# Layer 3 of the text tile with w2 stationary: high and low columns side by side, added by VectorE, transposed back

## The chip, the cores and the metric

The kernel runs on one core of one Trainium2 chip. The metric is the device time of one execution in microseconds. Three runs of the kernel before gave 350.98, 351.73 and 352.17 us (median 351.73). One further execution, 350.79 us long, was profiled; every row below is of that one. The engines are named as in the profile: PE (matmul), PEld (the PE's weight loads), DVE (VectorE), ACT (ScalarE), POOL (GpSimd) and SP (SyncE, which here issues DMAs).

## The reference

For each of 8 batches, a 3x256x256 image becomes one 256x256 map of edges: a weighted grey sum, two 3x3 filters, half the sum of their absolute values. 77 rows of text of 256 features are put beneath it, which gives 333 tokens of 256 features. Then comes a mixer with a residual, and then a feed-forward net with a residual, each on a layer norm of its input:

```python
h = concat([edges(x), txt], axis=1)                    # 333 x 256
h = h + mixer(layernorm(h))                            # norm, 3-tap filter, tanh/sigmoid gates, a scan over tokens
n = layernorm(h)
f = relu(s0 * (concat([n, -n]) @ sign(k0))) * 2        # 256+256 -> 1024
f = relu(s1 * (f @ sign(k1))) * 2                      # 1024 -> 1024
h = h + s2 * (f @ sign(k2))                            # 1024 -> 256
```

`sign(k)` has +1 where the boolean is true and -1 elsewhere. The change touches the last product alone, and of its 333 rows the 77 of the text.

## The kernel before

All work is done per batch. Within a batch a tensor has either tokens or features on the 128 partitions. The tokens form three tiles: two of 128 (the image rows, even and odd) and the text tile of 77. The 256 features form two halves, `NF = 2`, and the 1024 hidden units eight blocks of 128, `NH = 8`, worked on in four pairs.

The feed-forward net runs in f16. Activations are split into a high f16 part and a low f16 part (the rest), so that each product is two matmuls into one sum; the weights are plus or minus one, or a power of two, and need one part. Layers 1 and 2 (`both`, L990 to L992) hold a 128x128 block of weights in the array and move the 333 token columns of the high part and then of the low part. Their results lie with hidden units on the partitions. For each pair of blocks ACT writes the high part (`hidden_high`, L463) and DVE the low part (`hidden_low`, L737). For layer 1 these are `r0h` and `r0l`, for layer 2 `r1h` and `r1l`.

Layer 3 turns this round: the activations are the stationary operand and `w2` moves with its 256 columns, so the result lies with tokens on the partitions, as the residual and the store need it. Token tile `t`, block `k` and part (high, low) make one matmul (L1035). The tiles 0 and 1 share bank 0 of the PSUM tensor `LAYER3 = Q[1]`, the text tile is in bank 1. Each tile has an early share, blocks 0 to 5, and a late share, blocks 6 and 7, which need the last pair of layer 2.

The five engines run programs written out by hand, tied by semaphores. Each wait stands on one engine's queue, and what is behind it there waits too. A step `b` does the feed-forward net of batch `b`, the mixer of batch `b+1` and the image of batch `b+2`. Seven steps do so (the seventh has no image any more), and an eighth does the net of the last batch with `layer3_last` (L1047). On the PE a step is: layer 1, with the transposes of norm1 before its last pair; layer 2, with the mixer's matmuls in between; then the tail that is changed (L1070 to L1078):

```python
layer3(b, range(2), early)               # tokens, blocks 0..5: 24 matmuls
transposes(norm2, norm2_ok, n, pe_t2)    # six, L917
layer3(b, range(2, NT), early)           # text, blocks 0..5: 12 matmuls
wait(pe, r1l_ok, b, NPAIR)               # the last low part of layer 2
layer3(b, range(NT), late)               # tokens 8, text 4
```

On ACT the step ends with norm2 of the next batch (`normalize2`, L420, after DVE's `nmr2`, L721), the last `r1h`, `x2_high` (L459, the high part of the next layer 1's input) and norm1 of the batch after that (`normalize`, L414). On DVE it ends with the last `r1l`, `x2_low` (L732) and `finish` (L749 for the tokens, L753 for the text), which adds the residual h1 and hands the output to SP's stores. Layer 1 of the next step writes its second pair over `Q[1]` and waits for both halves of `finish` (L1004). DVE also carries the 16 filter taps of the image (L579), and POOL only the two inverse square roots of a step (L363, L367).

Of the kernel before, what the change touches and what calls it, by code (L numbers as in the profile page):

```python
# [14 lines left out]
ALU = mybir.AluOpType  # L15
# [5 lines left out]
P = 128  # L21
# [36 lines left out]
def early_fusion_kernel(nc, x, txt, row_pack, col_pack, w_pack, Wso, Wout, k0, k1, k2, out):  # L58
# [7 lines left out]
    NT = 3  # L66
# [6 lines left out]
    with ExitStack() as ctx:  # L73
        def sb(name, shape, dt=F32):
            return ctx.enter_context(nc.sbuf_tensor(name, shape, dt))
# [4 lines left out]
        def sig(name, per_batch, unit=1, start=0):  # L80
            return Signal(sem(name), per_batch, unit, start)
# [92 lines left out]
        x2l = sb("x2l", [P, NF, SW], F16)  # L174
        r0h = sb("r0h", [P, NH, SW], F16)
        r0l = sb("r0l", [P, NH, SW], F16)
        r1h = sb("r1h", [P, NH, SW], F16)
        r1l = sb("r1l", [P, NH, SW], F16)
        outb = sb("outb", [P, NT, D])


# [85 lines left out]
        pe_f1 = sig("pe_f1", NPAIR)  # L267
        pe_f2 = sig("pe_f2", NPAIR)
        pe_f3 = sig("pe_f3", 2)

        def wait(eng, signal, batch, k):
            eng.wait_ge(signal.sem, signal.at(batch, k))
# [107 lines left out]
        def _(act):  # L380
# [75 lines left out]
            def x2_high(n):  # L456
                for f in range(NF):
                    wait(act, pe_t2, n, f + 1)
                    act_fn(x2h[:, f, 0:S], A[:, f, 0:S], ACT.Copy).then_inc(x2h_ok.sem, 1)  # L459

            def hidden_high(n, q, src, produced, dst, done):
                wait(act, produced, n, q + 1)
                act_fn(dst[:, 2 * q:2 * q + 2, 0:S], src[:, :, 0:S], ACT.Relu).then_inc(done.sem, 1)  # L463
# [7 lines left out]
            def step(b, par, mixer=True, tokens=True):  # L471
                n, t, other = b + 1, b + 2, 1 - par
                h0_high(b, 0)
                h0_high(b, 1)
                if tokens:
                    gray_first(t, par)
                h0_high(b, 2)
                if mixer:
                    to_feature_major(n, 0)
                    middle_tap(n, 0)  # L480
                h0_high(b, 3)
                if mixer:
                    to_feature_major(n, 1)
                    middle_tap(n, 1)
                if tokens:
                    edge_first(t, par, 0, edge_init.sem, edge[0])
                    edge_first(t, par, 1, edge_init.sem, edge[1])
                h1_high(b, 0)
                if mixer:
                    gate_state(n)  # L490
                    gate_u(n)
                    gate_g(n)
                h1_high(b, 1)
                if tokens:
                    edge_fold(t)
                h1_high(b, 2)
                if mixer:
                    normalize2(n, other)
                h1_high(b, 3)
                if mixer:  # L500
                    x2_high(n)
                if tokens:
                    normalize(t, par)

# [49 lines left out]
        def _(dve):  # L554
# [188 lines left out]
            def h1_low(n, q):  # L743
                hidden_low(n, q, LAYER2[q], r1h_ok, r1h, r1l, r1l_ok)

            def finish(n, par):
                wait_before(dve, st_out, n)
                wait(dve, pe_f3, n, 1)
                V.scalar_tensor_tensor(outb[:, 0:2].rearrange("p t w -> p (t w)"), LAYER3[:, 0, 0:2 * D],  # L749
                                       s_all[:, 1:2], h1[:, par, 0:2].rearrange("p t w -> p (t w)"),  # L750
                                       ALU.mult, ALU.add).then_inc(fin.sem, 1)
                wait(dve, pe_f3, n, 2)
                V.scalar_tensor_tensor(outb[0:TXT, 2], LAYER3[0:TXT, 1, 0:D], s_all[0:TXT, 1:2],  # L753
                                       h1[0:TXT, par, 2], ALU.mult, ALU.add).then_inc(fin.sem, 1)
# [10 lines left out]
            def step(b, par, mixer=True, tokens=True):  # L765
                n, t, other = b + 1, b + 2, 1 - par
                h0_low(b, 0)
                h0_low(b, 1)
                h0_low(b, 2)
                if tokens:  # L770
                    gray_green(t, par)
                    gray_blue(t, par)
                if mixer:
                    mix_before(n, 0)
                    mix_after(n, 0)
                h0_low(b, 3)
                if mixer:
                    mix_before(n, 1)
                    mix_after(n, 1)
                if tokens:  # L780
                    edges(t, par, 0, 2)
                h1_low(b, 0)
                if tokens:
                    edges(t, par, 2, 3)
                if mixer:
                    scan_states(n)
                if tokens:
                    edges(t, par, 3, 15)
                h1_low(b, 1)
                if tokens:  # L790
                    edges(t, par, 15, 16)
                if mixer:
                    blend(n)
                if tokens:
                    tokens_done(t)
                    norm1_stats(t)
                    moments(t, ln1, st1, sum1, dif1, sq1, mom1)
                    norm1_variances(t, D)
                h1_low(b, 2)
                if mixer:  # L800
                    residual(n, other)
                    norm2_stats(n, other)
                    moments(n, ln2, st2, sum2, dif2, sq2, mom2)
                    norm2_variance(n, D)
                if tokens:
                    norm1_bias(t, par)
                    residual_bias(t, par)
                if mixer:
                    norm2_bias(n)
                if tokens:  # L810
                    norm1_residual(t)
                h1_low(b, 3)
                if mixer:
                    x2_low(n)
                if mixer:
                    finish(b, par)
                else:
                    finish_last(b, par)
# [89 lines left out]
        def _(pe):  # L908
# [116 lines left out]
                                        k == 0, k == NH - 1)  # L1025
                last.then_inc(pe_f2.sem, 1)

            def layer3(n, tiles, ks):

                for t in tiles:  # L1030
                    rows = P if t < 2 else TXT
                    dst = LAYER3[0:rows, t // 2, (t % 2) * D:(t % 2 + 1) * D]
                    for k in ks:
                        for part, r1 in enumerate((r1h, r1l)):
                            last = mm(dst, r1[:, k, t * P:t * P + rows], w2[:, k],  # L1035
                                      start=(k == 0 and part == 0 and t != 1), stop=(k == NH - 1 and part == 1),
                                      skip_group_check=True)
                    if t > 0 and ks[-1] == NH - 1:
                        last.then_inc(pe_f3.sem, 1)

            def layer3_last(n, ks):

                for t in range(NT):
                    rows = P if t < 2 else TXT
                    for k in ks:
                        for part, r1 in enumerate((r1h, r1l)):
                            last = mm(LAST3[t][0:rows], r1[:, k, t * P:t * P + rows], w2[:, k],  # L1047
                                      start=(k == 0 and part == 0), stop=(k == NH - 1 and part == 1))
                    if ks[-1] == NH - 1:
                        last.then_inc(last_f3, 1)  # L1050

            def step(b, mixer=True):
                n = b + 1
                for q in range(NPAIR - 1):
                    layer1(b, q)
                if mixer:
                    transposes(norm, norm_ok, n, pe_t1)
                layer1(b, NPAIR - 1)
                layer2(b, 0)
                if mixer:  # L1060
                    state_inputs(n)
                    u_inputs(n)
                    g_inputs(n)
                    state_output(n)
                layer2(b, 1)
                layer2(b, 2)
                if mixer:
                    mixer_output(n)
                layer2(b, 3)
                early, late = range(0, NH - 2), range(NH - 2, NH)  # L1070
                pe.wait_ge(w_ready[2], 1)
                wait(pe, r1l_ok, b, NPAIR - 1)
                if mixer:
                    layer3(b, range(2), early)
                    transposes(norm2, norm2_ok, n, pe_t2)
                    layer3(b, range(2, NT), early)
                    wait(pe, r1l_ok, b, NPAIR)
                    layer3(b, range(NT), late)  # L1078
                else:
                    layer3_last(b, early)  # L1080
                    wait(pe, r1l_ok, b, NPAIR)
                    layer3_last(b, late)
# [75 lines left out]
```

## Time and profile before

| | |
|---|---|
| runs | 350.98, 351.73, 352.17 us |
| profiled execution | 350.79 us |
| its span, first to last instruction | 349.0 us |
| PE busy | 340.4 us |
| DVE busy | 273.5 us |
| ACT busy | 162.8 us |
| layer 3 (L1035), 336 matmuls in seven steps | 273 ns mean of one |

A matmul's duration in the profile holds its way through the array, in which the next one already runs. What a matmul costs in a row of others is the distance from its start to the next start. The timelines give starts, so these distances are read there. "Idle before" tells how long the engine had nothing to run, and what ended that.

### The profile page before, as it was taken

The numbers are of one execution on the slowest core, as the hardware profiler recorded it, in microseconds if no ns is written. First come the engines' busy times: TensorE is split into PE (matmuls) and PEld (weight loads), VectorE is DVE, ScalarE is ACT, GpSimd is POOL, SyncE is SP. The second block draws the span as 40 slices with busy tenths as digits, with TensorE's granted clock in tenths as the row PEclk, the third lists the DMA queues.
The fourth block names the chain that finished last, engine by engine and source line by source line (L and its number), as shares of the span: only waits on it lengthen the run. The fifth ranks groups of instructions, "written<-read, shape, count | busy, mean of one in ns | idle before, by whom it ended". The sixth has DMA issues, their size and how long they took to land.

```text
span 349.0 us, 6183 instructions
## 1 busy us (share of the span) xinstructions
PE 340.4 (98%) x2244; PEld 246.1 (71%) x2244; DVE 273.5 (78%) x597; ACT 162.8 (47%) x296; POOL 24.1 (7%) x35
## 2 busy tenths in 40 slices
PE   6999899999999999999999999999999999999996
PEld 5884765678667876678667876678667876678665
DVE  3989799986999779986999779986999773445212
ACT  4656896207823475207823475217822465033110
POOL 4020200020000200020000200020000200000000
PEclk9999999999999999999999999999999999999999
DMA  7912003001210013001300014001100010001001
GB/s 204 333 26 77 0 24 108 2 1 50 80 42 1 0 63 107 0 0 48 91 29 0 0 62 107 0 0 49 30 0 0 0 39 3 0 0 41 2 0 39
DMA packets 11447, 14.45 MB, mean 41 GB/s; under 512 B 2148, under 2 KB 7208, under 8 KB 11432
## 3 DMA queue, kind: packets, MB, share of 16 engines
q1 hardware_dynamic: 11344, 14.17, 13.3%
q8 instruction: 9, 0.15, 0.2%
q10 hardware_dynamic: 88, 0.08, 0.1%
q14 instruction: 6, 0.05, 0.0%
HBM read 9.96 MB, written 2.73 MB: 36 GB/s over the span
## 4 chain that ended last, share of the span: by engine, by line
PE 92%; DVE 5%; DMA 1%; issue 0%; ACT 0%; POOL 0%; DVEq 0%; SPq 0%
PE psQ L991 25%; PE psQ L992 25%; PE psQ L1035 11%; PE psB L984 6%; PE psA L943 5%; PE psB L943 4%; PE psQ L936 4%; PE psA L917 3%; PE psB L950 2%; PE psA L975 2%; PE psB L954 1%; PE psB L991 1%; PE psB L992 1%; DMA rows_all<-in_row_pack_dram 1%; PE psQ L1047 1%; DVE w L879 1%
## 5 line engine op out<-in xcount | busy, mean ns | idle before, releaser
L991 PE MATMUL psQ<-r0h,w 128*128 128x333 f16 x512 | 145.7, 304 | 0.0
L992 PE MATMUL psQ<-r0l,w 128*128 128x333 f16 x512 | 145.7, 304 | 0.0
L991 PEld LDWEIGHTS psQ<-r0h,w 128*128 128x128 f16 x512 | 49.5, 97 | 26.4 <-issue 3.7
L992 PEld LDWEIGHTS psQ<-r0l,w 128*128 128x128 f16 x512 | 49.5, 97 | 23.0
L579 DVE SCALAR_TENSOR_TENSOR edge<-gray,taps,edge 128x512 f32<-128x512 f32 x96 | 65.6, 744 | 0.2
L463 ACT ACTIVATE r1h<-psQ 128x666 f16<-128x666 f32 x32 | 23.1, 723 | 68.8 <-PE psQ L992 68.8
L737 DVE SCALAR_TENSOR_TENSOR r1l<-psQ,r1h 128x666 f16<-128x666 f32 x32 | 27.2, 849 | 33.3 <-ACT r1h L463 33.3
L1035 PE MATMUL psQ<-w,r1h 128*128 128x256 f16 (+1 forms) x168 | 37.5, 273 | 0.0
L1035 PE MATMUL psQ<-w,r1l 128*128 128x256 f16 (+1 forms) x168 | 37.5, 273 | 0.0
L420 ACT ACTIVATE norm<-h,nmr,rs 128x256 f32<-128x256 f32 x21 | 11.1, 590 | 51.7 <-DVE nmr L721 51.7
L363 POOL TENSOR_TENSOR rs<-var,neg_half 128x3 f32<-128x3 f32 x16 | 13.6, 864 | 219.2 <-DVE var L637 219.2
L737 DVE SCALAR_TENSOR_TENSOR r0l<-psQ,r0h 128x666 f16<-128x666 f32 x24 | 20.3, 851 | 10.3 <-ACT r0h L463 10.3
L991 PE MATMUL psQ<-x2h,w 128*128 128x333 f16 x96 | 27.6, 305 | 0.5 <-DVE x2l L732 0.5
L992 PE MATMUL psQ<-x2l,w 128*128 128x333 f16 x96 | 27.6, 304 | 0.0
L463 ACT ACTIVATE r0h<-psQ 128x666 f16<-128x666 f32 x24 | 17.2, 720 | 15.1 <-PE psQ L992 15.1
L984 PE MATMUL psB<-w_out,zT 128*128 128x256 f32 (+1 forms) x96 | 22.3, 380 | 0.4 <-DVE zT L699 0.4
L943 PE MATMUL psA<-mixT,w_in 128*128 128x333 f32 x64 | 20.1, 456 | 0.0
L984 PEld LDWEIGHTS psB<-w_out,zT 128*128 128x128 f32 (+1 forms) x96 | 16.9, 180 | 4.5 <-DVE zT L699 1.5
L1035 PEld LDWEIGHTS psQ<-w,r1h 128*128 128x128 f16 (+1 forms) x168 | 17.5, 104 | 2.1
L1035 PEld LDWEIGHTS psQ<-w,r1l 128*128 128x128 f16 (+1 forms) x168 | 17.5, 104 | 1.4
L943 PE MATMUL psB<-mixT,w_in 128*128 128x333 f32 x56 | 16.8, 443 | 0.0
L943 PEld LDWEIGHTS psA<-mixT,w_in 128*128 128x128 f32 x64 | 11.5, 189 | 6.2 <-issue 1.9
(126 smaller groups left out, 498.8 us busy)
## 6 DMA issues: line engine op xcount, KB each, us to landing
img<-in_x_dram SPq DMA_DIRECT2D x7, 768.0 KB, 4.6
out_dram<-outb SPq DMA_DIRECT2D x7, 256.0 KB
gray<-gray SPq DMA_DIRECT2D x12, 112.0 KB, 2.1
k_raw<-in_L_ffn_k_dram SPq DMA_DIRECT2D x1, 1024.0 KB, 9.8
img<-in_x_dram SPq DMA_DIRECT2D x3, 256.0 KB, 4.7
w_in<-in_w_pack_dram SPq DMA_DIRECT2D x1, 704.0 KB, 7.6
h<-in_txt_dram SPq DMA_DIRECT2D x8, 77.0 KB
out_dram<-outb SPq DMA_DIRECT2D x7, 77.0 KB
```

Of the source, the lines that this page charges most:

```text
L363: nc.gpsimd.tensor_tensor(rs1[:, form], var1[:, form], neg_half[:], ALU.pow).then_inc(pow1.sem, 1)
L420: act_fn(norm2[:, t], h1[:, par, t], ACT.Identity, scale=rs2[:, t:t + 1], bias=nmr2[:, t:t + 1]).then_inc(norm2_ok.sem, 1)
L463: act_fn(dst[:, 2 * q:2 * q + 2, 0:S], src[:, :, 0:S], ACT.Relu).then_inc(done.sem, 1)
L579: V.scalar_tensor_tensor(edge[c][:], gray[:, par, dy:dy + 2, dx:dx + D], taps[:, tap:tap + 1], edge[c][:], ALU.mult, ALU.add).then_inc(edg ...
L737: V.scalar_tensor_tensor(dst[:, 2 * q:2 * q + 2, 0:S], src[:, :, 0:S], 0.0, high[:, 2 * q:2 * q + 2, 0:S], ALU.max, ALU.subtract).then_inc ...
L917: last = nc.tensor.transpose(A[:, f, t * P:t * P + rows], src[0:rows, t, f * P:(f + 1) * P], ident[0:rows, 0:rows])
L936: last = mm(Q[n][:, c, out_slot * D:(out_slot + 1) * D], m, gray[:, n, 1 + in_slot, dx:dx + D], start=(dx == 0 and in_slot == 0), stop=(dx ...
L943: last = mm(dst, w[:, k, f * P:(f + 1) * P], mixT[:, k], start=(k == 0), stop=(k == NF - 1))
L984: last = mm(Bk[0:rows, t // 2, (t % 2) * D:(t % 2 + 1) * D], lhs, w_out[:, k], start=(k == 0 and t != 1), stop=(k == NF - 1), skip_group_c ...
L991: mm(dst, lhs, high[:, k, 0:S], start=first, stop=False)
L992: return mm(dst, lhs, low[:, k, 0:S], start=False, stop=last)
L1035: last = mm(dst, r1[:, k, t * P:t * P + rows], w2[:, k], start=(k == 0 and part == 0 and t != 1), stop=(k == NH - 1 and part == 1), skip_g ...
```

## The change

In the seven steps with a mixer, the text tile of layer 3 is turned back to the manner of layers 1 and 2: a 128x128 block of `w2` is stationary, and the 77 high and the 77 low text columns move side by side, 154 in one matmul. For this `r1h` and `r1l` become halves of one tensor. Two feature halves by eight blocks are again 16 matmuls. The high and the low sums lie in separate columns of bank 1, with features on the partitions. ACT copies the low sums to SBUF (`text_low_half`, after `x2_high` and ahead of norm1), DVE adds the high sums to them (`sum_text`, after `x2_low` and ahead of `finish`), and the PE transposes the two feature halves back into bank 1 (`text_to_tokens`), from where `finish` takes them as before. In the late share the text now comes ahead of the tokens, so that the eight token matmuls stand between the last text matmul and the transposes.

```diff
-        r1h = sb("r1h", [P, NH, SW], F16)
-        r1l = sb("r1l", [P, NH, SW], F16)
+        r1 = sb("r1", [P, 2, NH, SW], F16)
+        r1h, r1l = r1[:, 0], r1[:, 1]
+        textT = sb("textT", [P, NF, TXT])
+        textL = sb("textL", [P, NF, TXT])
...
+            def text_low_half(n):
+                wait(act, pe_text, n, 1)
+                halves = LAYER3[:, 1].rearrange("p (f w) -> p f w", f=NF)
+                act_fn(textL[:], halves[:, :, TXT:2 * TXT], ACT.Copy).then_inc(text_lo.sem, 1)
...
                     x2_high(n)
+                    text_low_half(b)
                 if tokens:
                     normalize(t, par)
...
+            def sum_text(n):
+                halves = LAYER3[:, 1].rearrange("p (f w) -> p f w", f=NF)
+                wait(dve, text_lo, n, 1)
+                V.tensor_tensor(textT[:], halves[:, :, 0:TXT], textL[:], ALU.add).then_inc(text_sum.sem, 1)
...
                     x2_low(n)
                 if mixer:
+                    sum_text(b)
                     finish(b, par)
...
-            def layer3(n, tiles, ks):
+            def layer3(n, ks):
...
+            def layer3_text(n, ks):
+                for f in range(NF):
+                    dst = LAYER3[:, 1, f * D:f * D + 2 * TXT]
+                    for k in ks:
+                        last = mm(dst, w2[:, k, f * P:(f + 1) * P], r1[:, :, k, 2 * P:S],
+                                  start=(k == 0 and f == 0), stop=(k == NH - 1), skip_group_check=True)
+                if ks[-1] == NH - 1:
+                    last.then_inc(pe_text.sem, 1)
+
+            def text_to_tokens(n):
+                wait(pe, text_sum, n, 1)
+                for f in range(NF):
+                    last = nc.tensor.transpose(LAYER3[0:TXT, 1, f * P:(f + 1) * P], textT[:, f], ident)
+                last.then_inc(pe_f3.sem, 1)
...
-                    layer3(b, range(2), early)
+                    layer3(b, early)
                     transposes(norm2, norm2_ok, n, pe_t2)
-                    layer3(b, range(2, NT), early)
+                    layer3_text(b, early)
                     wait(pe, r1l_ok, b, NPAIR)
-                    layer3(b, range(NT), late)
+                    layer3_text(b, late)
+                    layer3(b, late)
+                    text_to_tokens(b)
```

## Rows read from the trace of the kernel before

**Rows 1.** Head of the page: span, busy time of each engine

```profile
span 349.0 us, 6183 instructions
PE 340.4 (98%) x2244; PEld 246.1 (71%) x2244; DVE 273.5 (78%) x597; ACT 162.8 (47%) x296; POOL 24.1 (7%) x35
```

**Rows 2.** Waits of PE, 44 to 350 us: who for whom, total, times, longest

```profile
PE psQ L991 <- DVE x2l L732: 0.5, 1, 0.5
```

**Rows 3.** DVE in one stretch: its length, busy time, clock, DMA share, GB/s

```profile
126.74:156.10 29.36, 28.71 (x63) 1.00 0.13 36
```

**Rows 4.** Timeline of DVE, third step: start, duration, instruction, idle before

```profile
126.74 0.85 DVE L737 SCALAR_TENSOR_TENSOR r0l<-psB,r0h 128x666 f16<-128x666 f32 x1 [0.28 <-ACT r0h L463]
...
156.87 0.16 DVE L721 SCALAR_TENSOR_TENSOR nmr<-mom,rs 128x3 f32<-128x3 f32 x1 [0.75 <-POOL rs L367]
...
159.29 0.85 DVE L737 SCALAR_TENSOR_TENSOR r1l<-psQ,r1h 128x666 f16<-128x666 f32 x1 [1.04 <-ACT r1h L463]
160.06 0.91 DVE L732 TENSOR_TENSOR x2l<-psA,x2h 128x333 f16<-128x333 f32 x2
161.29 0.75 DVE L749 SCALAR_TENSOR_TENSOR outb<-psQ,s_all,h 128x512 f32<-128x512 f32 x1 [0.32 <-PE psQ L1035]
```

**Rows 5.** Timeline of ACT, third step's tail

```profile
157.07 1.58 ACT L420 ACTIVATE norm<-h,nmr,rs 128x256 f32<-128x256 f32 x3 [7.65 <-DVE nmr L721]
158.56 0.70 ACT L463 ACTIVATE r1h<-psQ 128x666 f16<-128x666 f32 x1
159.16 0.77 ACT L459 ACTIVATE x2h<-psA 128x333 f16<-128x333 f32 x2
159.82 1.58 ACT L414 ACTIVATE norm<-h,nmr,rs 128x256 f32<-128x256 f32 x3
162.86 0.73 ACT L463 ACTIVATE r0h<-psQ 128x666 f16<-128x666 f32 x1 [1.46 <-PE psQ L992]
```

**Rows 6.** Timeline of PE, third step's tail

```profile
158.24 0.82 PE L917 MATMUL psA<-identw,norm 128*128 128x128 f32 x6
158.90 0.27 PE L1035 MATMUL psQ<-w,r1h 128*77 128x256 f16 x1
...
160.21 0.28 PE L1035 MATMUL psQ<-w,r1h 128*128 128x256 f16 x1
...
161.53 0.30 PE L991 MATMUL psQ<-x2h,w 128*128 128x333 f16 x1
161.67 0.30 PE L992 MATMUL psQ<-x2l,w 128*128 128x333 f16 x1
```

**Rows 7.** Timeline of PE's weight loads at the start of the late share

```profile
160.20 0.10 PEld L1035 LDWEIGHTS psQ<-w,r1h 128*128 128x128 f16 x1
160.22 0.10 PEld L1035 LDWEIGHTS psQ<-w,r1l 128*128 128x128 f16 x1
```

**Rows 8.** Chain of waits, first step: start, time without the overlap, instructions

```profile
77.42 2.62 PE psQ L1035 x24
...
86.78 0.57 PE psA L917 x6
```

**Rows 9.** Groups by line and shape: count, busy us, mean ns, idle before

```profile
L991 PEld LDWEIGHTS psQ<-r0h,w 128*128 128x128 f16 x512 | 49.5, 97 | 26.4 <-issue 3.7
L732 DVE TENSOR_TENSOR x2l<-psA,x2h 128x333 f16<-128x333 f32 x16 | 7.3, 498 | 2.0 <-ACT x2h L459 2.0
L429 ACT ACTIVATE hT<-psA,cols 128x77 f32<-128x77 f32 x16 | 6.5, 409 | 0.0
L459 ACT ACTIVATE x2h<-psA 128x333 f16<-128x333 f32 x16 | 6.2, 438 | 2.8 <-PE psA L917 2.8
L753 DVE SCALAR_TENSOR_TENSOR outb<-psQ,s_all,h 77x256 f32<-77x256 f32 x7 | 3.3, 471 | 0.0
L525 ACT ACTIVATE gray<-psQ 128x256 f32<-128x256 f32 x2 | 0.6, 371 | 0.0
```

**Rows 10.** Timelines of DVE and PE, seventh step's tail

```profile
314.03 0.85 DVE L737 SCALAR_TENSOR_TENSOR r1l<-psQ,r1h 128x666 f16<-128x666 f32 x1 [2.26 <-ACT r1h L463]
316.06 0.92 DVE L732 TENSOR_TENSOR x2l<-psA,x2h 128x333 f16<-128x333 f32 x2 [1.18 <-ACT x2h L459]
...
315.45 0.27 PE L1035 MATMUL psQ<-w,r1h 128*77 128x256 f16 x1
...
318.07 0.30 PE L991 MATMUL psQ<-x2h,w 128*128 128x333 f16 x1
```

More of the change, by code:

```diff
@@ L269, in early_fusion_kernel @@
         pe_f3 = sig("pe_f3", 2)
+        pe_text = sig("pe_text", 1)
+        text_lo = sig("text_lo", 1)
+        text_sum = sig("text_sum", 1)
         def wait(eng, signal, batch, k):
@@ L1026, in layer2 @@
                 last.then_inc(pe_f2.sem, 1)
-            def layer3(n, tiles, ks):
-                for t in tiles:
-                    rows = P if t < 2 else TXT
-                    dst = LAYER3[0:rows, t // 2, (t % 2) * D:(t % 2 + 1) * D]
+            def layer3(n, ks):
+                for t in range(2):
+                    dst = LAYER3[:, 0, t * D:(t + 1) * D]
                     for k in ks:
-                        for part, r1 in enumerate((r1h, r1l)):
-                            last = mm(dst, r1[:, k, t * P:t * P + rows], w2[:, k],
+                        for part, r1x in enumerate((r1h, r1l)):
+                            last = mm(dst, r1x[:, k, t * P:(t + 1) * P], w2[:, k],
                                       start=(k == 0 and part == 0 and t != 1), stop=(k == NH - 1 and part == 1),
                                       skip_group_check=True)
-                    if t > 0 and ks[-1] == NH - 1:
-                        last.then_inc(pe_f3.sem, 1)
+                if ks[-1] == NH - 1:
[6 more added lines that the diff above has]
+                                  start=(k == 0 and f == 0), stop=(k == NH - 1), skip_group_check=True)
+                if ks[-1] == NH - 1:
+                    last.then_inc(pe_text.sem, 1)
[3 more added lines that the diff above has]
+                    last = nc.tensor.transpose(LAYER3[0:TXT, 1, f * P:(f + 1) * P], textT[:, f], ident)
+                last.then_inc(pe_f3.sem, 1)
             def layer3_last(n, ks):
@@ L1045, in layer3_last @@
                     for k in ks:
-                        for part, r1 in enumerate((r1h, r1l)):
-                            last = mm(LAST3[t][0:rows], r1[:, k, t * P:t * P + rows], w2[:, k],
+                        for part, r1x in enumerate((r1h, r1l)):
+                            last = mm(LAST3[t][0:rows], r1x[:, k, t * P:t * P + rows], w2[:, k],
                                       start=(k == 0 and part == 0), stop=(k == NH - 1 and part == 1))
```

## The prediction, made before the changed kernel ran

> **What bounds the kernel now.** I read the page's head first [rows 1]: the PE is busy for 340.4 of 349.0 us, DVE for 78%. The table of waits, restricted to the PE from 44 us on, then names one wait of 0.5 us in the whole loop [rows 2]. Read alone, these two say: the PE is the bound, and every column taken off it is time won. The timelines around the change say something else, so I went through one step's tail (the third step, 155.6 to 161.6 us), engine by engine.
>
> DVE [rows 3, 4]: from the third low half of layer 1 at 126.74 until 156.10 it is busy for 28.71 of 29.36 us. Its next waits are 0.75 us for POOL's power and 1.04 us for ACT. ACT [rows 5] can begin norm2 only at 157.07, after DVE's `nmr2` at 156.87, and needs 1.58 us for its three tiles, up to 158.65; r1h of the fourth pair follows at once (158.56 + 0.70 = 159.26), then DVE's r1l (159.29 + 0.85 = 160.14). PE [rows 6]: the early text matmuls begin at 158.90, and twelve of them at 0.109 us (24 took 2.62 us, [rows 8]) end at 160.21, exactly where the late ones begin. That looks like an uninterrupted engine. But the first late weight load stands at 160.20 [rows 7], which is 0.06 after r1l's end, while a load that waits for nothing begins with the matmul before it, as the next one does (160.22, beside the matmul of 160.21); this one could have begun at 160.10. So the PE and the chain DVE, POOL, ACT, DVE arrive together, with about 0.01 us between them. That chain hangs on the beginning of the same step (r0h of layer 1's third pair), not on the PE's work since. What the PE saves before 160.21 becomes a wait for r1l; only what lies between r1l and the next step's layer 1, now 161.53 − 160.21 = 1.32 us, sets the loop's period.
>
> **The change, part by part.**
> *Early text, 12 matmuls.* One took 0.109 us for 256 columns [rows 8], that is 0.107 at 2.4 GHz plus 0.002. For 154 columns the same gives 0.067. No row has an f16 matmul that narrow. The nearest are the fp32 transposes: six in 0.57 us [rows 8], four of them 128 wide; put at 0.109 each (fp32 columns of twice the bytes, an assumption), they leave 0.067 for each 78-wide one, whose weights of 128 columns were loaded between. The upper bound is the weight load's own 97 ns [rows 9]; I take 0.067, for loads overlap. It saves 12 × 0.042 = 0.50 us per step. In six steps this ends as a wait: the late part still begins at 160.21.
> *Late text, 4 matmuls,* now ahead of the tokens: 160.21 + 4 × 0.067 = 160.48.
> *Late tokens, 8 matmuls,* unchanged: 160.48 + 8 × 0.109 = 161.35.
> *The hand-over.* The last text matmul starts at 160.41. After a 333-column matmul ACT begins 0.34 us after its start (layer 1's eighth matmul starts at 161.53 + 7 × 0.142 = 162.52, r0h at 162.86, [rows 5, 6]), of which 0.139 are its columns; so 0.20 + 0.064 = 0.265 here, and the low-half copy starts at 160.68 (ACT is free since 159.16 + 0.77 = 159.93). Its price: Copy out of PSUM took 438 ns for 333 elements and 371 for 256 [rows 9], 0.87 per element, so 0.28 us for 154, end 160.96. DVE is free of x2l at 160.06 + 0.91 = 160.97 [rows 4], so neither waits for the other; with the 0.03 seen between r1h and r1l the sum starts at 161.00. The nearest TENSOR_TENSOR from PSUM took 498 ns for 333 elements [rows 9]; the two finishing operations (0.75 for 512, 0.471 for 256) give 1.09 ns per element, hence 0.30 for 154, end 161.30. With the 0.06 that r1l took to reach the PE: 161.36. The PE's tokens end at 161.35. The new wait thus costs 0.01, with no reserve: what comes later here is paid in full. The cover is the eight token matmuls; without it the wait would be 0.88.
> Bounds of the hand-over: zero at best (ready before 161.35); at worst the nearest rows as they stand, 409 ns for an ACTIVATE of 128x77 out of PSUM and 471 for DVE's 77x256 [rows 9], 0.13 + 0.17 = 0.30 more per step. I take the derived values, as Copy and TENSOR_TENSOR are the rows of the same kind.
> *Two transposes.* 2 × 0.109 = 0.22, plus a weight load that can't be fetched ahead of the wait. For that: the six transposes at 158.24 took 0.66 instead of 0.57; their third tile was ready at 158.65 + 0.06 = 158.71, 0.03 after its turn, which leaves 0.06 for the exposed load. Bounds 0 and 0.14. Next layer 1: 161.36 + 0.06 + 0.22 = 161.64 against 161.53: **+0.11 us** in each of six steps.
> *The seventh step* has no token work for DVE: r1l ended at 314.03 + 0.85 = 314.88 [rows 10], long before the late part (315.45 + 12 × 0.109 = 316.76). Here the PE is the bound. Early text ends at 316.25, late text at 316.52, tokens at 317.39; copy 316.72 to 317.00, x2l until 316.98, sum 317.03 to 317.33, at the PE 317.39; transposes until 317.67, against 318.07: **−0.40 us**.
> *Queued behind the new waits.* Behind ACT's wait: norm1's three tiles (1.58 us), moved from 159.82 to 160.96, ending near 162.5; r0h of the next step comes at 162.97 and the transposes of norm1 only after three more pairs, so 0.4 us of cover remain. SP's text load waits for the same norm1, one step ahead of its use. Behind DVE's wait: the finish. The token half can start 0.31 after its last matmul (161.24), at 161.55, and ends at 162.30; the text half follows until 162.69. Layer 1's second pair, which writes over those banks, waits for them at 161.64 + 1.14 = 162.78 and 163.06: 0.4 and 0.3 us of cover. SP's stores leave 0.3 us later and nothing in the step stands behind them. The last step, L1047, only has a renamed variable.
> *Sum:* 6 × 0.11 − 0.40 = +0.26 us. The profiled execution took 350.79 us, with a span of 349.0; the median of the runs shown is 351.73, 0.94 higher. Differences carry over: 351.73 + 0.26 = 352.0 us.
>
> **The rivals.**
> *A, the early saving counts (faster).* If what r1l waits for were itself ahead once the PE is ahead, each step would gain what the seventh does: 7 × 0.40 = 2.8, time 348.9. For it: the page's 98% and the missing wait [rows 1, 2]. Against it: the load at 160.20 and DVE's 28.71 of 29.36 us [rows 3, 7].
> *B, the hand-over takes the place of the gain (slower).* One mechanism: the PE stands before the transposes while ACT's copy and DVE's sum run. It decides from 161.35 on, and each 0.1 us costs 0.7 over seven steps. At the worst rows above, 7 × 0.30 = 2.1 more, time 354.1. For it: the two engines' ends and the PE's tokens meet within 0.01, and the derived prices stand below every neighbouring row. Against it: both derivations use rows of the same operation.
> The Trainium skill, "ScalarE: Activation LUTs", section "Rules for kernel authors", budgets about 0.3 us per ACTIVATE (with a pointer bias) and 0.83 ns per element: 0.43 us here, by which the time would be about 353.1; its slope agrees with the 0.87 above, its fixed part does not agree with the 438 ns of a copy of 333.
> *C, narrow matmuls bound by their weight loads (slower).* At 0.097 us each, six steps read 160.21 + 0.39 + 0.87 + 0.28 = 161.75 (+0.22), the seventh 318.15 (+0.08): +1.4, time 353.1. For it: the load's 97 ns. Against it: the 78-wide transposes at 0.067.
> The Trainium skill, "TensorE: Matmul & The Clock Gate", section "Back-to-back issue gap", gives 81 ns per load-and-matmul pair at 128 columns and 131 at 512, so as an estimate some 84 ns at 154, and 352.6 us for the sum; but its line runs through 98 ns at 256 columns, where this trace has 109.
>
> **How the numbers follow.** Forecast 0.55 (its own range 351.4 to 352.8), A 0.13, B 0.20, C 0.12. A measurement of this kernel tells 0.3% (1.06 us) from no change. A is faster. Of the forecast's chance 0.47 lie within, 0.05 above, 0.03 below. B is slower with 0.17, within with 0.03; C 0.08 and 0.04. Together: faster 0.16, same 0.54, slower 0.30. Range: B's worst end above; below, a little past halfway to A: 350.3 to 354.1.
>
> **What would show it.** In the profile after, the first late text matmul should still stand 0.06 after r1l's end, with some 0.5 us of PE idle before it that now has r1l as its name; text matmuls 0.067 apart; low-half copy 0.28, sum 0.30; the first transpose within 0.1 us of the last token matmul's end; the period from one step's layer 1 to the next 39.1 (161.53 to 318.07 are four) + 0.1. A period that falls by 0.2 or more refutes the reading of r1l as the gate, and with it the forecast; an idle PE of 0.2 us or more before the transposes is B; text matmuls of 0.08 or more apart are C.

## The result, and the profile after

The changed kernel took 353.40 us (median of 22 runs) against 351.92 us for the kernel before in the same sessions: a ratio of 1.0044, with a 95% interval of 1.0026 to 1.0061. It is slower, by 0.4%. The forecast was 352.0 us, +0.26 us, with "same" as the likeliest outcome (0.54) and "slower" at 0.30; the measured time lies inside the range of 350.3 to 354.1 us.

Two medians of this kernel are a blunt tool: executions of one and the same kernel fall into groups of times some 1.4 us apart, and the median before lies in the gap between two of them (its middle times are 351.73 and 352.10). In the two profiled executions the difference arises ahead of the loop, which begins at 44.00 us before and at 45.59 us after: in the one after, the PE had stood idle for 2.35 us up to 8.40 us (1.65 us before) and was then granted a clock of 0.50 (1.2 GHz) from 9 to 11 us, against 1.00 (2.4 GHz) before. That is no part of the change: in experiment 3, which leaves the PE's program of the kernel before as it is, the loop begins at 45.55 us too, and in experiment 7, built on the changed kernel, at 44.40. So below I compare the *loop*, from the first layer 1 matmul of step 1 to that of step 8. It was 274.07 us before and is 275.12 us after: **+1.05 us**. The lowest times, 350.70 and 351.66, differ by 0.96. Here are the rows of the two loops, before and after: length, busy time of PE, PEld, DVE, ACT and POOL with the number of instructions, granted clock, DMA share, GB/s.

```profile
44.00:318.07 274.07, 274.07 (x1848) 195.46 (x1849) 229.21 (x490) 129.87 (x240) 15.94 (x19) 1.00 0.10 30
45.59:320.71 275.12, 273.05 (x1863) 192.37 (x1864) 231.41 (x497) 131.97 (x247) 15.94 (x19) 1.00 0.09 30
```

Next the views that answer to rows 1 and 2: the head of the page after, and its table of waits of the PE from 45 us on.

```profile
span 351.6 us, 6225 instructions
PE 340.3 (97%) x2258; PEld 243.6 (69%) x2258; DVE 275.9 (78%) x604; ACT 164.9 (47%) x303; POOL 24.1 (7%) x35
...
PE psQ L1064 <- DVE r L749: 2.0, 6, 0.3
PE psQ L1010 <- DVE x2l L744: 0.5, 1, 0.5
```

A wait for r1l (written `r` now) has appeared, in six of the seven steps, where [rows 2] had none. Note the head: the PE's busy time is that of [rows 1] to 0.1 us, though 3.1 us of matmuls net were meant to go (7 × (0.67 − 0.22)). In the loop alone it fell by 1.02 us (274.07 to 273.05); the start at the lower clock added most of that again. And even the loop's busy time doesn't show what was saved, as it counts the way of the last matmul through the array: of the 0.49 us per step found below it leaves 0.33 as idle.

The second view is the third step's tail, the timelines of PE, PEld, ACT and DVE, in answer to [rows 4 to 7].

```profile
161.07 0.98 PE L1064 MATMUL psQ<-r,w 128*128 128x154 f16 x12
162.38 0.44 PE L1064 MATMUL psQ<-r,w 128*128 128x154 f16 x4 [0.33 <-DVE r L749]
162.66 1.03 PE L1053 MATMUL psQ<-w,r 128*128 128x256 f16 x8
163.56 0.45 PE L1073 MATMUL psQ<-identw,textT 128*77 128x128 f32 x2
163.85 0.30 PE L1010 MATMUL psQ<-x2h,w 128*128 128x333 f16 x1
...
162.37 0.25 PEld L1064 LDWEIGHTS psQ<-r,w 128*128 128x128 f16 x4 [0.52 <-DVE r L749]
...
162.86 0.30 ACT L470 ACTIVATE textL<-psQ 128x154 f32<-128x154 f32 x1 [0.76 <-PE psQ L1064]
163.06 1.57 ACT L419 ACTIVATE norm<-h,nmr,rs 128x256 f32<-128x256 f32 x3
...
161.47 0.85 DVE L749 SCALAR_TENSOR_TENSOR r<-psQ,r 128x666 f16<-128x666 f32 x1 [1.04 <-ACT r L474]
162.24 0.91 DVE L744 TENSOR_TENSOR x2l<-psA,x2h 128x333 f16<-128x333 f32 x2
163.19 0.32 DVE L762 TENSOR_TENSOR textT<-psQ,textL 128x154 f32<-128x154 f32 x1
163.74 0.75 DVE L767 SCALAR_TENSOR_TENSOR outb<-psQ,s_all,h 128x512 f32<-128x512 f32 x1 [0.23 <-PE psQ L1053]
```

The twelve early text matmuls begin at 161.07 and end at 161.88 by the distance of 0.068. r1l ends at 161.47 + 0.85 = 162.32, the late load stands at 162.37. The PE stood for 0.49 us: the 0.50 that the early text saved. From the late part to the next layer 1 it is now 163.85 − 162.38 = 1.47 us, against 1.32 in [rows 6].

The third view is the same place in the second step, PE and PEld.

```profile
123.11 1.03 PE L1053 MATMUL psQ<-w,r 128*128 128x256 f16 x8
124.02 0.44 PE L1073 MATMUL psQ<-identw,textT 128*77 128x128 f32 x2
124.52 0.31 PE L1010 MATMUL psQ<-x2h,w 128*128 128x333 f16 x1
...
124.01 0.21 PEld L1073 LDWEIGHTS psQ<-identw,textT 128*77 128x77 f32 x2
124.52 0.10 PEld L1010 LDWEIGHTS psQ<-x2h,w 128*128 128x128 f16 x1 [0.29 <-issue]
```

From the first transpose to the next layer 1 it is 0.50 us here, and 0.29 in the third step. The load of layer 1 waits for nothing that the profile shows ("issue"). The PE's loop holds two steps, and behind the second, fourth and sixth stands its branch; after the sixth it isn't taken.

The fourth view is the busy time by step, in the columns of the loops' rows: the fourth and the seventh step of the kernel before, then the second, third, fourth and seventh step of the kernel after.

```profile
161.53:200.69 39.16, 39.16 (x266) 27.88 (x264) 34.57 (x75) 18.97 (x35) 2.51 (x3) 1.00 0.11 37
...
279.01:318.07 39.06, 39.06 (x266) 28.07 (x264) 19.63 (x40) 14.73 (x27) 0.85 (x1) 1.00 0.03 10
```

```profile
84.95:124.52 39.57, 39.18 (x268) 27.41 (x266) 35.16 (x76) 19.48 (x38) 2.52 (x3) 1.00 0.12 39
124.52:163.85 39.33, 39.00 (x267) 27.51 (x268) 34.82 (x76) 19.05 (x37) 2.52 (x3) 1.00 0.11 37
163.85:203.35 39.50, 39.15 (x268) 27.42 (x266) 35.09 (x76) 19.45 (x37) 2.52 (x3) 1.00 0.13 37
...
281.99:320.71 38.72, 38.72 (x269) 27.58 (x268) 19.96 (x41) 15.81 (x30) 0.85 (x1) 1.00 0.03 10
```

Before, the first step took 39.21 us, steps two to six 39.15 to 39.17, and the seventh 39.06. After, the steps without a taken branch (one, three, five and six) lost 0.15 to 0.17 us each, those with one (two and four) 0.40 and 0.34, and the seventh gained 0.35.

### The profile page after: what moved, and what is told of

Same layout as the page of the kernel before. It is cut to its first block, busy times and chain, and to the rows that moved or that the text cites. A ratio compares the mean times of both kernels' runs of the same rounds, so it can differ in the third digit from the quotient of the medians.

```text
span 351.6 us, 6225 instructions
## 1 busy us (share of the span) xinstructions
PE 340.3 (97%) x2258; PEld 243.6 (69%) x2258; DVE 275.9 (78%) x604; ACT 164.9 (47%) x303; POOL 24.1 (7%) x35
## 4 chain that ended last, share of the span: by engine, by line
issue 63%; PE 25%; DVE 5%; POOL 4%; DMA 1%; ACT 1%; POOLq 0%; DVEq 0%; SPq 0%
PE psQ L1010 6%; PE psQ L1011 6%; PE psQ L955 4%; POOL rs L368 3%; PE psB L1003 2%; PE psQ L1053 1%; DMA rows_all<-in_row_pack_dram 1%; POOL rs L372 1%; PE psQ L1082 1%; PE psA L962 1%; PE psB L962 1%; DVE w L898 1%; PE psA L936 0%; ACT norm L425 0%; PE psQ L1064 0%
## 5 line engine op out<-in xcount | busy, mean ns | idle before, releaser
L474 ACT ACTIVATE r<-psQ 128x666 f16<-128x666 f32 x32 | 23.1, 722 | 68.8 <-PE psQ L1011 68.8
L749 DVE SCALAR_TENSOR_TENSOR r<-psQ,r 128x666 f16<-128x666 f32 x32 | 27.2, 849 | 33.3 <-ACT r L474 33.3
L1053 PE MATMUL psQ<-w,r 128*128 128x256 f16 x224 | 26.7, 272 | 0.0
L1053 PEld LDWEIGHTS psQ<-w,r 128*128 128x128 f16 x224 | 21.7, 98 | 2.8
L962 PEld LDWEIGHTS psB<-mixT,w_in 128*128 128x128 f32 x56 | 10.6, 189 | 5.1
L936 PE MATMUL psA<-identw,norm 128*128 128x128 f32 (+1 forms) x96 | 12.7, 263 | 0.7 <-DVE norm L738 0.7
```

What stands on the lines that cost most here:

```text
L749: V.scalar_tensor_tensor(dst[:, 2 * q:2 * q + 2, 0:S], src[:, :, 0:S], 0.0, high[:, 2 * q:2 * q + 2, 0:S], ALU.max, ALU.subtract).then_inc ...
L936: last = nc.tensor.transpose(A[:, f, t * P:t * P + rows], src[0:rows, t, f * P:(f + 1) * P], ident[0:rows, 0:rows])
L962: last = mm(dst, w[:, k, f * P:(f + 1) * P], mixT[:, k], start=(k == 0), stop=(k == NF - 1))
L1053: last = mm(dst, r1x[:, k, t * P:(t + 1) * P], w2[:, k], start=(k == 0 and part == 0 and t != 1), stop=(k == NH - 1 and part == 1), skip_g ...
```

## The experiments

Theory: the late share is gated by r1l (it can't begin before r1l is written), at the end of the chain DVE, POOL, ACT, DVE; what the PE saves ahead of it turns into waiting; behind it the change adds work, and the loop's branch, which can be taken only after the new wait, has lost its cover (the matmuls that run meanwhile). The rivals are in each expectation. For each run the row shown is that of the loop: its bounds, length and busy times, in the columns of the fourth view.

**1. The early text left out of the kernel before.**

```diff
-                    layer3(b, range(2, NT), early)
```

(and the late text then starts its own sum).

> The kernel before, with the twelve early text matmuls of each of the seven steps left out (blocks 0 to 5 are missing from the text rows). They take 12 x 0.109 = 1.31 us of PE per step. My theory (r1l, the end of the chain DVE, POOL, ACT, DVE, sets the late share): the first six steps keep their 39.15 to 39.2 us, the PE stands 1.3 us before the late share, only the seventh gains its 1.3: loop (first layer 1 matmul of step 1 to that of step 8) 274.1 to 272.8 us, time -1.3. Rival A (PE work saved ahead of r1l counts): each step -1.3, time -9.2.

The loop and its seventh step, the table of waits of the PE, and the third step's PE:

```profile
44.62:317.44 272.82, 265.93 (x1764) 186.91 (x1765) 228.92 (x489) 129.90 (x240) 15.94 (x19) 1.00 0.09 30
279.69:317.44 37.75, 37.75 (x254) 26.75 (x252) 19.27 (x39) 14.73 (x27) 0.85 (x1) 1.00 0.03 10
...
PE psQ L1035 <- DVE r1l L737: 6.9, 6, 1.1
...
158.88 0.84 PE L917 MATMUL psA<-identw,norm 128*128 128x128 f32 x6
160.86 0.28 PE L1035 MATMUL psQ<-w,r1h 128*128 128x256 f16 x1 [1.15 <-DVE r1l L737]
```

The loop is 1.25 us shorter, all of it in the seventh step (37.75 instead of 39.06 us). The first six take 39.17 to 39.22 us, as before, with 1.31 us of matmuls each less to do: the PE stands idle and the wait is put down to r1l. Rival A had −9.2; the median fell by 2.05 us (350.41 us against 352.46, a ratio of 0.9956 with 0.9935 to 0.9978), of which 1.25 are the loop. That is the direct proof of the gate, in the kernel *before* and without the change. The page's 98% for the PE was true and still no measure of what a saved matmul is worth.

**2. The PE's loop written out, in the changed kernel.**

```diff
-            with pe.Fori(0, B - 3, 2) as b0:
-                for par in range(2):
-                    step(b0 + par)
+            for b in range(B - 2):
+                step(b)
```

> The changed kernel with the PE's loop of two steps written out as six steps, so that no branch stands on its queue. In the changed kernel the steps before a branch back (the second and the fourth) are 0.2 us longer than the others. My theory (the branch, 0.25 us, can be taken only after the new wait and has just two transposes to hide behind): steps two and four fall to the 39.33 of their neighbours, loop 275.1 to 274.7, time -0.4. Rival (the two steps are longer for another reason, such as a buffer used every second batch): loop unchanged.

```profile
44.94:319.61 274.67, 272.68 (x1863) 192.33 (x1863) 231.37 (x497) 132.12 (x247) 15.94 (x19) 1.00 0.10 30
```

Six steps now take 39.32 to 39.35 us, and the loop is 0.45 shorter than in the changed kernel: the two excesses of 0.2 us were the branch. (In the total, 352.88 us against 352.46 before, a ratio of 1.0009 with 0.9987 to 1.0031, that is below what can be told; the loop tells it.) The kernel before has the same branch and its steps don't differ: there a microsecond of late matmuls is still queued when r1l lets the sequencer go on. The trace has the branch itself, on the PE's sequencer, before and after: shortest, median and longest duration in ns, first and last start.

```profile
L1114 PEldq COMPARE_BRANCH  x3: 76/212/251, 121.4 to 277.8; - x3
L1151 PEldq COMPARE_BRANCH  x3: 76/213/246, 124.1 to 281.8; - x3
```

It lasts 0.25 and 0.21 us where it is taken and 0.08 where it isn't, in both kernels alike. Before, it stands at 121.4 in the second step, and the next layer 1 at 122.37, behind the queued matmuls. After, it stands at 124.1, just behind the new wait, with the transposes from 124.02 as its only cover, and layer 1 comes at 124.52.

**3 and 4. r1h ahead of norm2 on ACT, in the kernel before and in the changed one.**

```diff
-                if mixer:
-                    normalize2(n, other)
                 h1_high(b, 3)
+                if mixer:
+                    normalize2(n, other)
```

> The kernel before, with ACT's last r1h ahead of norm2 instead of behind it. ACT is idle for 7.65 us before norm2, r1h's source is ready some 1.2 us before, so r1l should end about 1 us earlier. My theory (the PE and that chain arrive together, so the PE's own work is the next bound, at once): the late share no longer waits, steps 39.1 to 39.2, time 0 to -0.5. Rival (r1l alone was the bound): each step shorter by several tenths, time -3 or more.

> The changed kernel with the same move of r1h ahead of norm2. My theory: with r1l out of the way the 0.50 us saved in the early text count; each step becomes 0.36 us shorter than before (as the seventh of the changed kernel), with 0.2 more in the two steps before a branch: loop about 271.9 us against 274.1 before and 275.1 changed, time -2.2 against before. Rival (the wait only moves to another gate, norm2's third tile or the hand-over): loop near 275, time as the changed kernel.

The kernel before with the move, its loop and its r1l in the third step; then the changed kernel with the move, its loop and PE, ACT and DVE in the third step:

```profile
45.55:319.62 274.07, 274.07 (x1848) 195.93 (x1849) 229.34 (x490) 131.24 (x240) 15.94 (x19) 1.00 0.10 30
...
159.74 0.85 DVE L737 SCALAR_TENSOR_TENSOR r1l<-psQ,r1h 128x666 f16<-128x666 f32 x1
```

```profile
45.61:317.75 272.14, 272.04 (x1862) 192.46 (x1863) 231.49 (x497) 133.51 (x247) 15.94 (x19) 1.00 0.10 30
...
160.11 1.25 PE L1064 MATMUL psQ<-r,w 128*128 128x154 f16 x16
161.20 1.03 PE L1053 MATMUL psQ<-w,r 128*128 128x256 f16 x8
162.10 0.45 PE L1073 MATMUL psQ<-identw,textT 128*77 128x128 f32 x2
162.38 0.30 PE L1010 MATMUL psQ<-x2h,w 128*128 128x333 f16 x1
...
157.02 0.73 ACT L474 ACTIVATE r<-psQ 128x666 f16<-128x666 f32 x1 [6.40 <-PE psQ L1011]
158.28 1.58 ACT L425 ACTIVATE norm<-h,nmr,rs 128x256 f32<-128x256 f32 x3 [0.53 <-DVE nmr L733]
...
159.38 0.84 DVE L749 SCALAR_TENSOR_TENSOR r<-psQ,r 128x666 f16<-128x666 f32 x1
```

In the kernel before the move does nothing at all: 274.07 us both times, time 0.9997 with 0.9981 to 1.0012. r1l ends at 160.59, 2.50 us ahead of the next layer 1 instead of 1.39, and the PE hasn't a moment to use it, for its own work ended at the very instant. The first late weight load now stands at 161.67, a matmul ahead of the late part at 161.78, as the prediction says of a load that waits for nothing. In the changed kernel the same move is worth 2.98 us: the sixteen text matmuls run through in one piece (160.11 to 161.20), r1l ends at 160.22, 0.7 ahead of the late part. The ratio against the kernel before is 0.9940 (0.9916 to 0.9964). The two edits together win what neither wins alone, and the early saving, which was lost in the change, counts to the full.

**5. The late tokens ahead of the late text, in the changed kernel.**

```diff
-                    layer3_text(b, late)
                     layer3(b, late)
+                    layer3_text(b, late)
```

> The changed kernel with the late tokens ahead of the late text again, so that nothing stands between the last text matmul and the transposes. My theory (the hand-over over ACT and DVE costs 0.88 to 0.95 us from the last text matmul to the first transpose, and the eight token matmuls cover it to 0.03): each of the seven steps 0.9 longer than in the changed kernel, loop 275.1 to 281.4, time +6. Rival (hops and copies mostly run beside other work, the order does not matter): loop within 0.5 of 275.1.

The loop, the waits of the PE, and the third step's PE:

```profile
45.61:326.85 281.24, 273.96 (x1862) 192.81 (x1863) 231.12 (x497) 132.09 (x247) 15.97 (x19) 1.00 0.09 29
...
PE psQ L1073 <- DVE textT L762: 5.2, 7, 0.7
...
165.04 0.43 PE L1064 MATMUL psQ<-r,w 128*128 128x154 f16 x4
166.21 0.44 PE L1073 MATMUL psQ<-identw,textT 128*77 128x128 f32 x2 [0.74 <-DVE textT L762]
```

+6.12 us, 0.87 in each of the seven steps; the time ratio is 1.0202 (1.0165 to 1.0240, from two runs). From the end of the text's columns (165.04 + 4 × 0.068 = 165.31) to the first transpose it is 0.90 us. So the hand-over costs what was worked out, and in the changed kernel its cover by the eight token matmuls is real.

**6 and 7. Both costs taken out.** Number 6 is number 4 with the PE's loop written out. Number 7 puts the two transposes into the next step as well:

```diff
                         last = both(LAYER1[q][:, m, 0:S], w0[:, k, lo:lo + P], k, x2h, x2l,
                                     k == 0, k == NF - 1)
+                        if (q, k, m) == (0, 0, 0) and n > 0:
+                            text_to_tokens(n - 1)
...
                     layer3(b, late)
-                    text_to_tokens(b)
```

> The changed kernel with r1h ahead of norm2 and the PE's loop written out. My theory (the two costs are separate): steps one to six at 38.82, the seventh 38.71, loop 272.14 to 271.7, time -2.4 against before. Rival (with r1l out of the way something else gates the steps before a branch): steps two and four stay near 39.0, loop 272.1.

> The same, with the two transposes of the text moved behind the first two matmuls of the next step's layer 1, where neither the hand-over nor their weight load can hold the PE. My theory: the 0.03 of waiting and the 0.07 of the load not fetched ahead go, 0.10 per step, steps near 38.72, loop 271.7 to 271.0, time -3.1 against before. Rival (the finish of the text now comes too late for layer 1's second pair, or norm2's third tile gates the step): loop 271.7 or more.

The loop of number 6; then of number 7 its loop and the third step's PE:

```profile
45.61:317.23 271.62, 271.62 (x1862) 192.53 (x1863) 231.33 (x497) 133.56 (x247) 15.97 (x19) 1.00 0.10 31
```

```profile
44.40:315.10 270.70, 270.70 (x1861) 192.77 (x1861) 231.28 (x496) 133.54 (x247) 15.97 (x19) 1.00 0.10 31
...
160.35 0.30 PE L1010 MATMUL psQ<-x2h,w 128*128 128x333 f16 x1
160.49 0.30 PE L1011 MATMUL psQ<-x2l,w 128*128 128x333 f16 x1
160.63 0.38 PE L1075 MATMUL psQ<-identw,textT 128*77 128x128 f32 x2
160.85 0.30 PE L1010 MATMUL psQ<-x2h,w 128*128 128x333 f16 x1
...
315.38 0.38 PE L1075 MATMUL psQ<-identw,textT 128*77 128x128 f32 x2
```

Number 6 gives 0.52 us on number 4, of which 0.42 are in the two steps with a taken branch (39.08 and 39.01 us there, 38.85 and 38.82 here). Number 7's loop is another 0.92 shorter, but 0.22 of that has only moved: the transposes of the seventh step now stand at 315.38, behind the end of the loop at 315.10 (from there to the span's end it is 31.13 us instead of 30.90). The gain is 0.70, the 0.10 per step that was expected; steps two to seven show it one by one (38.85 to 38.75 in the second). The two transposes cost 0.22 us there, from 160.63 to 160.85: neither the wait nor the weight load is left. Number 7 took 349.26 us against 351.34, a ratio of 0.9933 (0.9912 to 0.9953): it beats both kernels, and with the 0.22 counted in, its loop is 3.15 us shorter than that of the kernel before.

## Why the prediction was right, and where it was not

The gate was read rightly from the profile before. The direction of the expected value was right, its size was not: +0.26 was forecast, and +1.05 is the measured loop. So the outcome that was thought likeliest, no difference, is not the one that came. That the time lies inside the range is luck in part: the upper end was set by the worst case of rival B, which didn't happen, and not by what did cost the time. One reading of the rows was off without consequence: the one wait in [rows 2] isn't in the loop, it stands ahead of its first matmul, at 44.00 us; the PE was busy for all 274.07 us of the loop.

- *The early text turns into a wait.* Right: 0.50 was forecast, 0.49 is seen, and experiments 1, 3 and 4 show the gate from both sides. Rival A falls.
- *Text matmuls at 0.067 us.* 0.068 by experiment 4 (1.09 us for sixteen). Rival C falls. The Trainium skill's line in "TensorE: Matmul & The Clock Gate", section "Back-to-back issue gap", gave 84 ns as an estimate between its two figures; the trace doesn't agree with it.
- *The hand-over.* The copy took 299 ns (0.28 forecast), the sum 319 (0.30). In the third step the sum ended at 163.51, the tokens' turn at 162.66 + 8 × 0.109 = 163.53, the first transpose stands at 163.56: a wait of 0.03 instead of 0.01. Rival B falls; experiment 5 shows how large it would have been. The 0.43 us by "ScalarE: Activation LUTs" of the Trainium skill, section "Rules for kernel authors", are not borne out for this copy, which has no pointer bias.
- *Two transposes and the load that isn't fetched ahead.* 0.22 + 0.07 (163.56 to 163.85), forecast 0.22 + 0.06.
- *Together,* +0.15 to 0.17 instead of +0.11 in an undisturbed step: 0.05 too little, in six steps 0.3 us. These are small errors of one sign: for the links of a chain without reserve I had taken derived prices that lie below every neighbouring row.
- *The seventh step* gained 0.35, not 0.40.
- **The step that failed is "Queued behind the new waits".** It names what stands behind ACT's and DVE's wait and the layer 1 behind the PE's, but not the PE's own loop branch. The sequencer came to it only when the wait ahead of it was over. Before, it followed r1l's wait with some 1.3 us of matmuls queued. After, two transposes of 0.29 us cover it, and 0.2 us stick out, twice: +0.42 us, the largest part of the loop's miss of 0.79. Experiment 2, without the branch, gives it back.
- *The sum of the steps as they were:* 6 × 0.16 + 2 × 0.21 − 0.35 = 1.03, against 1.05 measured. The median of the runs moved by 1.48; the 0.43 between isn't in the loop. From the end of the loop to the end of the span the two profiles agree (30.91 and 30.89 us), so I put it down to the start of the execution, which no experiment here isolates.

The Trainium skill, "Advanced Engine Details and Errata", section "Control Flow Timing", has about 108 ns for a compare-and-branch. What stuck out here behind 0.29 us of cover was 0.21 us (experiment 2 took 0.45 us off, for two of them), so an estimate from that figure would have called the branch covered; the trace doesn't agree with the figure, its taken branches last 0.21 to 0.25 us.

## What to carry to other kernels

Before pricing a saving on a busy engine, look for the first wait behind it whose end stands within a few hundredths of that engine's own: a weight load that began 0.06 us after another engine's end, and not beside the matmul before it, was here the mark of a gate that the table of waits doesn't list. The saving ahead of this gate was worth nothing until the gate was moved (but for the seventh step, which the gate doesn't hold), and moving the gate was worth nothing without the saving; try the two together. And if a new wait is put at the end of a loop's body, count the branch among what stands behind it.

## What the runs showed of the hardware

- The PE's loop branch lasted 0.21 to 0.25 us where it was taken. With more than 1 us of matmuls queued when the sequencer reached it, it cost nothing; with 0.29 us of transposes it cost 0.2 us per pass.
- f16 matmuls of 154 columns with a new 128x128 weight load for each run 0.068 us apart, though a load lasts 0.096 to 0.098 us in the profile.
- Two fp32 transposes of 77 columns of weights cost 0.29 us behind a wait and 0.22 us where their loads could be fetched ahead.
